# Attention scores for the row maxima: two heads per step in 64-row halves of TensorE's array

### What does this kernel compute?

```python
# x: (8, 2048, 1024); 16 heads of 64
xn = _layernorm(x, axis=-1)
x = x + _L0_attn_ref(xn, Wq, Wk, Wv, Wo) + _L0_ffn_ref(xn, Wg, W1, W2, W3)

def _L0_attn_ref(x, Wq, Wk, Wv, Wo):
    q, k = rotary(x @ Wq.T), rotary(x @ Wk.T)      # per head
    v = x @ Wv.T
    scores = jnp.einsum('bhqd,bhkd->bhqk', q, k) * Dh ** (-0.5)
    scores = jnp.where(causal, -jnp.inf, scores)
    attn = jax.nn.softmax(scores, axis=-1)
    out = jnp.einsum('bhqk,bhkd->bhqd', attn, v)
    return out.transpose(0, 2, 1, 3).reshape(B, T, C) @ Wo.T

# _L0_ffn_ref: top-2 of 8 experts, hidden 2730, silu(h1) * h2, gated sum
```

### What does the change do?

The first scores of two neighbouring heads are made by two matmuls that each contract only the 64 rows of their own head (rows 0 to 63, rows 64 to 127), each into its own bank of the ring of three. Before, one matmul contracted all 128 rows of one head, the other 64 of which hold zeros at that time (or the maxima's rows, filled later). The two mask matmuls follow together. VectorE's maxima instructions are the same, one to a bank, in the order of the new pairs (the two heads of a chunk, then the next chunk). TensorE waits once for a pair, until all maxima but the last one issued are done; before it waited for each score until all but the last two were. The plan of the turned groups is made for pairs, with MR_LAG and GAP 4 instead of 3 and BURST 4 for a pair instead of 2 for a score.

```diff
@@ -40,9 +40,9 @@
 NI = 2 * NB
 PREFILL = 5
 NM = 6
-MR_LAG = 3
-GAP = 3
-BURST = 2
+MR_LAG = 4
+GAP = 4
+BURST = 4
 NC_LN = 6
 NC_QK = 4
 NC_SCAT = 6
@@ -94,7 +94,7 @@
 
 
 def rows_at(p):
-    return min(max(GROUPS[p + 1] + MR_LAG, START + 1 + p), N_GR)
+    return min(max(GROUPS[p + 1] + MR_LAG, START + 2 + 2 * p), N_GR)
 
 
 def due(n_s):
@@ -104,7 +104,8 @@
 
 def turned_after():
     n2, out = 0, []
-    for n_s in range(1, N_GR + 1):
+    for n_s in range(2, N_GR + 1, 2):
+        out.append(n2)
         n2 = max(n2, min(n2 + BURST, due(n_s)))
         out.append(n2)
     return out
@@ -652,21 +653,26 @@
                     r.then_inc(p_v, 1)
 
 
-            def scores(p, h, c):
+            def scores(p, j, c):
                 nonlocal n_s
                 q = ORDER[p % NB]
                 w = min(512, (q + 1) * 128 - c * 512)
                 last = c == n_ch(p) - 1
-                o = (n_s % 3) * 512
-                if n_s >= 3:
-                    e.wait_ge(v_mx, n_s - 2)
-                r = e.matmul(pp[:, o:o + w], qa_ht[:, h, q * 128:(q + 1) * 128],
-                             ka_ht[p // NB][:, h, c * 512:c * 512 + w], start=True, stop=not last)
+                if n_s >= 2:
+                    e.wait_ge(v_mx, n_s - 1)
+                for r in range(2):
+                    o = ((n_s + r) % 3) * 512
+                    rows = slice(r * 64, r * 64 + 64)
+                    i = e.matmul(pp[:, o:o + w], qa_ht[rows, j * 2 + r, q * 128:(q + 1) * 128],
+                                 ka_ht[p // NB][rows, j * 2 + r, c * 512:c * 512 + w], start=True, stop=not last)
+                    if not last:
+                        i.then_inc(p_s1, 1)
                 if last:
-                    r = e.matmul(pp[:, o + w - 128:o + w], i128b[:], tri[:, 0:128],
-                                 start=False, stop=True)
-                r.then_inc(p_s1, 1)
-                n_s += 1
+                    for r in range(2):
+                        o = ((n_s + r) % 3) * 512
+                        e.matmul(pp[:, o + w - 128:o + w], i128b[:], tri[:, 0:128],
+                                 start=False, stop=True).then_inc(p_s1, 1)
+                n_s += 2
 
             def max_rows(p):
                 slot = row_slot(p)
@@ -738,14 +744,14 @@
                     e.wait_ge(d_k1, 32)
                 if p >= NB:
                     e.wait_ge(d_q1[p % 2], 64 * ((p - NB) // 2 + 1))
-                for h in range(NH):
+                for j in range(NH // 2):
                     if p >= NB + 4:
-                        for _ in range(2):
+                        for _ in range(4):
                             if n_reg < NBLK:
                                 e.reg_load(reg_e[n_reg], tab[0:1, n_reg:n_reg + 1])
                                 n_reg += 1
                     for c in range(n_ch(p)):
-                        scores(p, h, c)
+                        scores(p, j, c)
                         if n_m < NI and rows_at(n_m) == n_s and n_s < N_GR:
                             max_rows(n_m)
                             n_m += 1
@@ -1312,9 +1318,10 @@
             for p in range(NI):
                 if p == ROUTE:
                     route()
-                for h in range(NH):
+                for j in range(NH // 2):
                     for c in range(n_ch(p)):
-                        maxima(p, h, c)
+                        for r in range(2):
+                            maxima(p, j * 2 + r, c)
                         while n_ao < 2 * NI and pv_done(n_ao) < n_s:
                             attended(n_ao)
                             n_ao += 1
```

### Where does the old version spend its time?

The page is one execution under the profiler, slowest core; times in us unless marked ns, Lnnn a source line. Parts: engine busy times, 40 slices in busy tenths (PEclk is TensorE's granted clock), DMA queues, the critical chain, the costliest instruction groups (busy, mean ns, idle before and its releaser), DMA issues.

```text
span 2046.7 us, 45904 instructions; the slowest of 8 cores (2023.2 to 2046.7 us)
## 1 busy us (share of the span) xinstructions
PE 1802.2 (88%) x18393; PEld 1316.3 (64%) x18393; DVE 1011.0 (49%) x1981; ACT 733.1 (36%) x1434; POOL 249.6 (12%) x357
## 2 busy tenths in 40 slices
PE   3899888898899978999999989999998999599860
PEld 2554435677677645998999989999996444244320
DVE  4777977898999822222222212222222555355644
ACT  1453215898799845332333323333332000000000
POOL 3001033200100000111111101011100000011106
PEclk8999989999999999999999999999999999799985
DMA  9998336566879696989888987987875578999998
GB/s 190 183 181 138 93 93 131 132 120 127 121 117 138 105 276 228 160 156 176 179 161 173 183 184 150 186 156 158 170 148 198 205 269 276 336 319 297 318 331 287
DMA packets 133484, 386.13 MB, mean 189 GB/s; under 512 B 21792, under 2 KB 51744, under 8 KB 126240
## 3 DMA queue, kind: packets, MB, share of 16 engines
q0 software_dynamic: 39568, 172.09, 47.6%
q1 hardware_dynamic: 70096, 139.80, 21.8%
q10 hardware_dynamic: 23616, 71.31, 10.2%
HBM read 444.26 MB, written 129.76 MB: 280 GB/s over the span
## 4 chain that ended last, share of the span: by engine, by line
PE 61%; DMA 22%; DVE 7%; ACT 3%; issue 3%; POOL 2%; SPq 1%; POOLq 0%; ACTq 0%; DVEq 0%
PE pp L844 17%; PE pp L883 9%; DMA hid_d<-hst 9%; PE pp L848 6%; DMA hq<-hid_d 5%; PE pp L611 4%; PE pp L712 4%; PE pp L663 4%; DVE cmx L1276 3%; PE pp L693 3%; PE pp L887 3%; PE pp L777 2%; DMA xt<-x 2%; PE pp L649 2%; DMA w<-w_b 2%
## 5 line engine op out<-in xcount | busy, mean ns | idle before, releaser
L844 PE MATMUL pp<-w,xgT 128*128 x4928 | 562.8, 270 | 2.3 <-DVE rs L1334 1.2
L844 PEld LDWEIGHTS pp<-w,xgT 128*128 128x128 bf16 x4928 | 469.1, 98 | 43.7 <-issue 3.1
L1346 DVE TENSOR_TENSOR hid<-sil,pp 128x250 bf16<-128x250 f32 x396 | 163.4, 417 | 582.5 <-ACT sil L1023 579.4
L1276 DVE TENSOR_REDUCE cmx<-pp 128x1 f32<-128x512 f32 (+3 forms) x640 | 352.0, 603 | 55.0 <-PE pp L663 39.6
L883 PE MATMUL pp<-w,hq 128*128 x1232 | 283.6, 394 | 48.5 <-DMA hq<-hid_d 25.2
L988 ACT ACTIVATE pt<-pp 128x512 bf16<-128x512 f32 (+3 forms) x640 | 305.0, 531 | 39.8 <-PE pp L712 21.5
L1023 ACT ACTIVATE sil<-pp 128x250 f32<-128x250 f32 x396 | 149.0, 383 | 416.5 <-PE pp L844 325.9
L883 PEld LDWEIGHTS pp<-w,hq 128*128 128x128 bf16 x1232 | 122.8, 101 | 208.5 <-issue 75.7
L663 PE MATMUL pp<-ka,qa 128*128 128x512 bf16 (+3 forms) x640 | 218.4, 354 | 19.1 <-DVE cmx L1276 14.1
L712 PE MATMUL pp<-qa,ka 128*128 128x128 bf16 x2176 | 223.1, 219 | 10.3 <-ACT qa L973 8.2
L712 PEld LDWEIGHTS pp<-qa,ka 128*128 128x128 bf16 x2176 | 156.9, 98 | 60.5 <-ACT qa L973 14.3
(11 more groups left out here) (168 smaller groups left out, 1805.0 us busy)
## 6 DMA issues: line engine op xcount, KB each, us to landing
w<-w_l POOLq DMA_DIRECT2D x176, 500.0 KB, 17.4
w_b<-w_l POOLq DMA_DIRECT2D x44, 1024.0 KB, 10.2
w<-w_b ACTq DMA_DIRECT2D x34, 1024.0 KB
hq<-hid_d SPq DMA_DIRECT2D x36, 768.0 KB
hq<-hid_d SPq DMA_DIRECT2D x36, 640.0 KB
hid_d<-hst SPq DMA_DIRECT2D x88, 256.0 KB, 10.9
y_d<-yac ACTq DMA_DIRECT2D x18, 1024.0 KB, 20.8
w<-w_b SPq DMA_DIRECT2D x10, 1024.0 KB
```

The source lines that it names most:

```text
L844: r = e.matmul(pp[:, po:po + 2 * HC], xgT[:, xo:xo + 128], w12[c % 2][k][:, bass.ds(v, 2 * HC)], start=k == 0, stop=k == KC - 1)
L1276: e.reduce_max(cm_hc[:, p % 4, h ^ 1, c:c + 1], pp[:, o:o + w], axis=AX.X).then_inc(v_mx, 1)
L1346: e.tensor_tensor(hid[n % 4][:].rearrange("p (j s) -> p j s", j=2)[:, 0:w, 0:HC], sil[n % 2][:].rearrange("p (j s) -> p j s", j=2)[:, 0:w, ...
```

### How fast was the old version?

| | before |
|---|---|
| median of runs, us | 2056.53 (2054.41, 2056.53, 2146.31) |
| profiled execution, us | 2048.47 |
| its span on the slowest core, us | 2046.7 |
| mean granted TensorE clock, per core | 0.957 to 0.961 |
| busy: TensorE / VectorE / ScalarE | 88% / 49% / 36% |

### Did it help?

Slower: a run takes 2.2% more time than it did.

The kernel became slower: 2099.76 us median (2097.5 to 2106.13) against 2055.91 for the kernel before, a ratio of 1.0221 with a 95% interval of 1.0192 to 1.0249. That is about 45 us. In some executions of any of these kernels the cores of one die run at a lower granted clock and the time is several per cent longer; the ratios leave these out. The profiled execution took 2106.13 us, with a span of 2104.3 us on its slowest core, core 2. The profile shown of before is that of core 7, again the slowest of its run; that execution, at 2048.47 us, was 8 us faster than the median of its kernel.

The account below looks back on a forecast made before the run. VectorE was taken as the tightest of three nearly full engines, its 55.0 us of idle bounding the gain; layout changes eat TensorE's saving, and 2056.5 - 25 (idle regained) + 30 (ring waits) gives about 2062 us, range 2026 to 2106.

Parts of the forecast that it names:

- VectorE sets the pace: Attention stage, about 237 to 715 us: three engines nearly full, VectorE tightest, its maxima busy 352.0 us, idle 55.0 us before them.
- the three stretches: Three 50 us stretches of the attention stage: VectorE busy 45.0, 43.2, 45.6 us, TensorE 48.2, 43.8, 43.9, at full clock.
- 25 us of idle time won back: VectorE's idle before its maxima: 55.0 us bounds the gain from a faster TensorE; at most half, about 25 us, expected.
- The ring of three: A pair takes two of three banks and waits for all maxima but one; narrow chunks: 0.1 us for 320 pairs, 30 us.
- 59 us of TensorE work saved: Score matmuls side by side: 0.22 us for each of 224 full pairs, 49 us, plus about 10 from 96 narrower ones.
- 50 us of layout changes: TensorE between whole array and halves: if half of 0.16 us shows at each of 640 changes, about 50 us.
- The slow way that was named: Layout changes show in full, 640 x 0.16 = 102 us against 59 saved; with the ring's coupling, near 2110 us.

### Why was the prediction right in its range and wrong in its balance?

The prediction held that the time would not change visibly (2062 us, range 2026 to 2106), as 25 us won back from VectorE's idle time would pay for 30 us lost to the ring of three banks. The time was 2099.8 us, 2.2% slower, inside the range and near its upper end. It is the width of the range that held: about 6 us more were forecast and about 45 came, and none of the gain.

**The main cause.** About half of the loss is the grouping of TensorE's instructions. Before, every first score was followed by one turned group, sometimes none or two; now two scores stand together and the turned groups behind them come mostly in twos and threes in one piece, so that VectorE more often finds no new bank filled. With the whole array and a wait for each bank, so that only this order was left of the change, the kernel was 1.15% slower (ratio 1.0115, interval 1.0063 to 1.0166); with one score at a time in the same new order of heads, and with the same larger gaps, it was 0.18% slower (1.0018, interval 1.0003 to 1.0033). That puts the grouping at 1.0%, and by the two intervals at 0.4 to 1.5%. The other half, 1.1%, came from the halves and the joint wait together (TensorE waits once for both banks of a pair). Over the order alone the joint wait added 0.6% without halves (1.0171), the halves 0.75% without the joint wait (1.0190), and both 1.06% (1.0221). The intervals of these three ratios overlap. The length of the attention stage in the traces, as a mean over cores, is sharper: 472.6 us before, 483.3 with one score at a time in the new order, 501.3 with the order alone, and then 519.7 with the joint wait and the whole array (four cores, at a granted clock of 0.956 to 0.960), 518.9 with the halves and a wait for each bank, and 519.7 with both. Either of the two brings the whole of the second half, and the other adds nothing to it; why, stays open. The first of these steps, 10.7 us, is uncertain, as the times give it 0.2% and the profiled execution of the kernel before was 8 us faster than its median.

Not all of the loss stands behind turned groups. In the first 88 groups, where there are none yet and TensorE projects the values between the scores, this part took 94.1 us before and 105.7 after in the mean of the cores, and 101.3 with the order alone. The granted clock in this part was 0.91 to 0.94 before and 0.87 to 0.89 after; how much of the 11.6 us is the clock, no run separates.

**VectorE sets the pace: half right.** The maxima's instructions kept their cost, 352.0 us before and 353.5 us after. But TensorE was as full: in the three stretches by which the prediction called VectorE the tightest, TensorE was busy for 135.8 us and VectorE for 133.8, and from 345 to 705 us before the change TensorE was busy for 333.4 us of 360 and VectorE for 329.1. The chain of work that ended last in that stretch ran for 65% through TensorE's matmuls and for 16% through the maxima on this core, 7, and for 52% and 24% on core 0. With each score alone in a half of the array, which only lengthens TensorE's stream, the stage grew by 83 us; on one core of that run TensorE was busy for 353.9 of the same 360 us, and the maxima were 2% of the chain. So either engine can hold up the other. What the length of the stage followed was VectorE's idle time before the maxima: 55.0 us before, 66.4 with one score at a time in the new order, 86.8 with the order alone, 103.4 with the whole change, each on the slowest core.

**25 us of idle time won back: wrong, the step that failed.** The prediction took the idle time for a lack of TensorE work done, so that a shorter score would shrink it. The saving was used up by the way into the halves and out of them, as shown below, and when TensorE came counted as much as how much it did: the idle time rose by 48.4 us. Counted in the trace after (core 7, from the first turned group on), 162 pairs found TensorE waiting for a bank, or at most 0.2 us late, and VectorE lost only 3.4 us before them; 114 pairs came more than 0.2 us after their banks were free, and VectorE lost 60.3 us before those. Before the change TensorE was as late for 437 of 552 scores, but with 34.3 us of idle time before them, as it waited for one bank with up to two others still filled. The 85 pairs with three or more turned groups just ahead of them carried 43.7 of the 63.7 us. Yet a cap of three groups changed nothing (1.0212), as the same groups then stand elsewhere: 100 pairs instead of 85 have three ahead of them.

**The ring of three: right as a mechanism, with the wrong moment and size.** The prediction feared the delay of the wait, load and matmul on narrow chunks, at 30 us. That delay, 0.48 us in the median from the load of such a waiting pair to its first maxima, is shorter than one maxima of 512 columns (0.61 us), and cost little: the 3.4 us above. What cost was lateness behind the turned groups. Letting each score wait for its own bank, with the halves kept, left the ratio at 1.0190, so the joint wait was not the reason there; in the whole array it went with a stage 18 us longer (519.7 against 501.3 us).

**59 us of TensorE work saved, 50 us of layout changes: the saving was right, the price too low, and nothing was left.** The halves do run side by side: two matmuls of 512 columns in 0.39 us. But one visit to a half costs 0.20 us (0.444 against 0.245 us from the start of the matmul before a score of 512 columns to the start of the one after it): 0.09 us or more going in, since the weights are no longer loaded under the matmul before, and 0.10 us coming out, where the next matmul starts 0.32 us after the score and not 0.22. This is not hidden in part, as the prediction had it; it shows at every visit, for 320 pairs 64 us. Without this price the second matmul of a wide pair would indeed have been saved (0.46 - 0.445 + 0.20 = 0.215 us, against the 0.22 forecast). With it a pair of 512 columns takes at least 0.445 us where two whole matmuls in a row take 0.46 us, and a masked pair of 128 columns takes at least 0.41 us where two in the whole array take 0.25. So the saving was used up on wide pairs and overdrawn on narrow ones. With halves taken one at a time, where nothing runs side by side, the kernel was 5.2% slower (ratio 1.0516), the price of 640 visits and of a lower granted clock on its slowest cores (0.924 to 0.934); on cores at 0.953 to 0.957 the stage grew by 83 us.

The Trainium skill, "TensorEngine Tiling (Array Packing)", Key Properties, says that changing the tiling mode drains TensorE while the tiles themselves work independently. The trace agrees with both: 0.39 us for two matmuls, 0.20 us for going in and out. The same page of the Trainium skill, Theoretical Speedup, gives up to 2x where a dimension is 64 or less, as the contraction is here; in this kernel a pair between matmuls of the whole array came to 0.46 / 0.445 = 1.03x.

**The slow way that was named** took the layout change in full, 102 us at 640 changes, and 2110 us. The layout change was 64 us. The order and the joint wait, for which it had allowed some 10 us, cost 1.7% without any half in the kernel (ratio 1.0171), about 35 us. The time it gave was nearer than the forecast itself, but by one term too large and one too small.

### What carries over to other kernels?

Where one in-order engine feeds two others through small rings, look at how finely its instructions alternate; gathering two feeds and their follow-ups into pieces cost about 1% here with no work added. A visit to half of the array cost 0.20 us here, for one matmul as for two side by side, so one pair of 512 columns at a time gained next to nothing. That the halves would pay with several pairs in a row follows from this price, but no run tried it. A consumer's idle time can say that the producer came late, and not that it had too much to do: look at what stood ahead of the late instruction before cutting the instruction itself. And a cost that one run doesn't show may be hidden by another: the halves and the joint wait each cost about 18 us of the stage when added alone to the new order, and no more together.

### What did the runs show of the hardware?

A single matmul of 512 columns in 64 rows is modelled at 0.39 us against 0.38 in the whole array, but each lone one between matmuls of 128 rows held TensorE's stream for 0.444 us instead of 0.245. The two changes are separate: at least 0.12 us from the last whole-array matmul to the first in a half, where it was 0.03, and 0.32 us from a matmul of 512 columns in a half to the next of the whole array, where it was 0.22. Both are the same for one matmul and for two side by side. All of these are at a granted clock of 0.98 or more, the level of 2.4 GHz.
